# Three expert feed-forwards: block 0's tokens and two weight splits made in the attention's last batch, its output projection behind expert 0

**Trace summary.** One profiled execution on the slowest core, in us unless ns is written; L12 is line 12 of the kernel. 1 busy time (PEld: TensorE's weight loads), 2 busy tenths in 40 slices (PEclk: granted clock), 3 DMA queues, 4 the chain that ended last, 5 costly groups with the idle time before them and its releaser, 6 DMA issues.

```text
span 1917.7 us, 38917 instructions
## 1 busy us (share of the span) xinstructions
PE 1748.5 (91%) x14476; PEld 1181.0 (62%) x14476; DVE 1147.9 (60%) x3394; ACT 1084.6 (57%) x2172; POOL 589.4 (31%) x1171
## 2 busy tenths in 40 slices
PE   5999955799988999989999999979998999889997
PEld 2555524455557889864444455548884555479997
DVE  5788837588863322246777656636657888533443
ACT  1788831388874444437777755533334888644442
POOL 4344211333312221313333344323343443122221
PEclk9999977699998999989999999969997999989999
DMA  4444200454410000203323144300022554000000
GB/s 139 134 123 126 76 17 1 137 168 140 128 36 7 1 1 1 64 25 119 105 86 100 40 119 137 90 1 1 1 66 90 170 158 126 1 1 7 6 7 6
DMA packets 114854, 132.38 MB, mean 69 GB/s; under 512 B 14934, under 2 KB 78700, under 8 KB 114668
## 3 DMA queue, kind: packets, MB, share of 16 engines
q1 hardware_dynamic: 114668, 129.90, 22.2%
HBM read 83.45 MB, written 46.40 MB: 68 GB/s over the span
## 4 chain that ended last, share of the span: by engine, by line
PE 80%; DVE 7%; ACT 5%; issue 5%; POOL 1%; DMA 0%; SPq 0%; POOLq 0%; DVEq 0%
PE ps_s L1383 15%; PE ps_av L1134 13%; PE ps_s L1092 12%; PE ps_t L1361 10%; PE ps_t L1107 4%; PE ps_s L1361 4%; PE ps_t L1118 3%; DVE mx L1517 3%; ACT prob L878 2%; PE ps_m L1142 2%; PE ps_m L1176 2%; PE ps_m L1190 2%; PE ps_m L1182 2%; PE ps_m L1169 1%; PE ps_t L1120 1%
## 5 line engine op out<-in xcount | busy, mean ns | idle before, releaser
L878 ACT ACTIVATE prob<-ps_t 128x512 f32<-128x512 f32 (+1 forms) x1152 | 616.5, 586 | 164.4 <-PE ps_t L1107 156.5
L1517 DVE TENSOR_REDUCE mx<-ps_s 128x1 f32<-128x512 f32 x752 | 477.5, 683 | 107.6 <-PE ps_s L1092 106.1
L1092 PE MATMUL ps_s<-kst,qst 32*128 32x512 f32 (+2 forms) x1248 | 370.0, 482 | 32.1 <-DVE mx L1517 18.9
L1383 PEld LDWEIGHTS ps_s<-w_ffn,prob 128*128 128x128 f32 x2688 | 313.9, 192 | 9.9 <-issue 1.2
L1383 PE MATMUL ps_s<-w_ffn,prob 128*128 128x128 f32 x2688 | 319.3, 276 | 0.0
L1107 PE MATMUL ps_t<-qmx,kst 32*128 32x256 f32 (+1 forms) x2304 | 305.9, 333 | 6.1 <-ACT prob L878 6.1
L1134 PE MATMUL ps_av<-prob,vaug 128*32 128x256 f32 (+1 forms) x4608 | 307.1, 385 | 2.7 <-ACT avs L919 2.7
L1092 PEld LDWEIGHTS ps_s<-kst,qst 32*128 32x128 f32 x1248 | 158.9, 189 | 221.5 <-issue 92.7
L1032 ACT ACTIVATE prob<-ps_t,b1c 128x512 f32<-128x512 f32 x204 | 125.3, 685 | 239.0 <-PE ps_t L1361 239.0
L1761 DVE SCALAR_TENSOR_TENSOR avs<-ps_s,comb,avs 128x128 f32<-128x128 f32 x336 | 94.7, 345 | 256.2 <-PE ps_s L1383 256.2
L803 POOL TENSOR_TENSOR kst<-w_ffn,kst 128x512 fp32r<-128x512 f32 x88 | 112.0, 1274 | 310.0 <-ACT kst L1008 310.0
(11 more groups left out here) (227 smaller groups left out, 2290.1 us busy)
## 6 DMA issues: line engine op xcount, KB each, us to landing
kst<-k_parts SPq DMA_DIRECT2D x128, 256.0 KB, 3.4
qst<-q_parts SPq DMA_DIRECT2D x160, 128.0 KB, 3.7
k_parts<-k_hi SPq DMA_DIRECT2D x64, 256.0 KB, 3.0
q_parts<-q_hi SPq DMA_DIRECT2D x80, 128.0 KB, 2.4
ctxT<-in_ctxT SPq DMA_DIRECT2D x32, 256.0 KB, 2.7
k_parts<-k_lo SPq DMA_DIRECT2D x32, 256.0 KB, 3.3
q_parts<-q_lo SPq DMA_DIRECT2D x40, 128.0 KB, 2.4
w_ffn<-in_F_w SPq DMA_DIRECT2D x18, 256.0 KB, 3.3
```

Of the source, the lines that this page charges most:

```text
L878: nc.scalar.activation(row[:, S * kt:S * kt + w], ps_t[TURN[unit(ph, g, n) % 8]][:, 0:w], ACT.Exp).then_inc(sig["exp_done"], 1)
L1092: pe.matmul(dst, qst[p][strip, g, q * 128:(q + 1) * 128], kst[p][strip, g, 0:nk], start=True, stop=True).then_inc(sig["s_ready"], 1)
L1383: mm = pe.matmul(dst, h[:, c, 128 * q:128 * (q + 1)], w2c, start=(c == 0 and not bias), stop=(c == nc_h - 1))
L1517: dve.tensor_reduce(mx[:, buf, i:i + 1], src, AX.X, ALU.max, negate=True).then_inc(sig["max_done"], 1)
```

**Starting point.**

| what | value |
|---|---|
| time, median of 3 | 1923.28 us |
| the profiled execution's own time | 1919.51 us |
| its span | 1917.7 us |
| TensorE matmul, busy | 1748.5 us (91%) |
| VectorE, busy | 1147.9 us (60%) |
| ScalarE, busy | 1084.6 us (57%) |
| GpSimd, busy | 589.4 us (31%) |
| chain that ended last, TensorE's share | 80% |
| mean granted clock of TensorE | 0.952 |

**Reference program.**

```python
x = x + _L0_xattn_ref(_layernorm(x), ctx_1024, ...)    # phase A0, 16 heads of 8
x = x + _L0_ffn_ref(_layernorm(x), ...)                # F0, quantised
x = x + _L1_xattn_ref(_layernorm(x), ctx_1024, ...)    # A1
x = x + _L1_ffn_ref(_layernorm(x), ...)                # F1: 8 experts and a shared one
x = x + _L2_xattn_ref(_layernorm(x), ctx_1024, ...)    # A2
x = x + _L2_ffn_ref(_layernorm(x), ...)                # AS (self-attention), then F2
x = x + _L3_xattn_ref(ctx_1024, ctx_1024, _layernorm(x), ...)   # A3
x = x + _L3_ffn_ref(_layernorm(x), ...)                # F3: 8 experts

# an expert feed-forward (F1; F3 has no shared expert, F2 has silu(x w1) * (x w2))
logits = xf @ gate_w + gate_b
top_w, top_i = jax.lax.top_k(logits, K)                # K = 2
gw = jax.nn.softmax(top_w, axis=-1)
combine = (gw[:, :, None] * jax.nn.one_hot(top_i, E)).sum(axis=1)
for e in range(E):
    h = jax.nn.gelu(xf @ w1[e] + b1[e], approximate=False)
    out = out + combine[:, e:e + 1] * (h @ w2[e] + b2[e])
```

**Patch.** In the last batch element of A1, AS and A3 the engines now also do the start of the feed-forward that follows: VectorE normalises block 0 at the start of group 2, ScalarE copies the high weights of expert 0 (group 2) and 1 (group 3) and the tokens (group 3), TensorE turns the tokens at the start of group 3, GpSimd makes the low parts. Behind the last element's values TensorE runs expert 0's first product, then the two transposes of the sums, expert 1's first product, the next transpose, the gate, expert 0's second product and the output projection. VectorE takes the last residual and its statistics behind the gates of block 0, and GpSimd the power behind a later weight split. `xf` and `acc` get buffers of their own, the second transpose of the sums goes to `ps_av`, and the extra pair of weight buffers is now that of expert 0.

```diff
+NEXT_FFN = {"A1": "F1", "AS": "F2", "A3": "F3"}
+BEHIND = {f: a for a, f in NEXT_FFN.items()}
...
-        xf = avs[:, 0:2, :].rearrange("p g (q d) -> p (g q) d", d=D)
-        acc = avs[:, 2:4, :].rearrange("p g (q d) -> p (g q) d", d=D)
+        xf = sb("xf", [128, TB, D])
+        acc = sb("acc", [128, TB, D])
...
-        w_third = sb("w_third", [128, 2, SK], F32R)
-        w_parts = [(kst[1][:, 0, :], kst[1][:, 1, :]), (kst[1][:, 2, :], kst[1][:, 3, :]), (w_third[:, 0, :], w_third[:, 1, :])]
+        w_first = sb("w_first", [128, 2, SK], F32R)
+        w_parts = [(w_first[:, 0, :], w_first[:, 1, :]), (kst[1][:, 0, :], kst[1][:, 1, :]), (kst[1][:, 2, :], kst[1][:, 3, :])]
...
+        def turned_in(what, ph, bt):
+            return ps_av if what == "AVT1" and ph in NEXT_FFN and bt.b == B - 1 else ps_m
...
 # GpSimd
+                        if last and ph in NEXT_FFN:
+                            if g == 2:
+                                pool.wait_ge(w_in[NEXT_FFN[ph]], W_PARTS[NEXT_FFN[ph]] * 16)
+                                low_weights(NEXT_FFN[ph], 0, 0)
+                            if g == 3:
+                                low_weights(NEXT_FFN[ph], 0, 1)
+                                low_tokens(NEXT_FFN[ph], 0)
...
+                        if blk == 0 and e == turn + 1:
+                            result_power(BEHIND[ph], Batch(B - 1))
...
 # ScalarE
+                                if last and ph in NEXT_FFN:
+                                    if (g, k, half) == (2, 0, 0):
+                                        act.wait_ge(w_in[NEXT_FFN[ph]], W_PARTS[NEXT_FFN[ph]] * 16)
+                                        high_weights(NEXT_FFN[ph], 0)
+                                    elif (g, k, half) == (3, 0, 0):
+                                        high_weights(NEXT_FFN[ph], 1)
+                                    elif (g, k, half) == (3, 0, 1):
+                                        read_block(NEXT_FFN[ph], 0)
...
-                act.wait_ge(w_in[ph], W_PARTS[ph] * 16)
-                wait(act, "x_new", cnt.start("x_new", ph))
-                for e in range(turn):
-                    high_weights(e)
+                if turn == 3:
+                    high_weights(ph, 2)
...
 # TensorE
+                                if last and ph in NEXT_FFN and (g, k, half) == (3, 0, 0):
+                                    take_misc("fxt_read", cnt.at("fxt_read", NEXT_FFN[ph], 0))
+                                    turn_block(NEXT_FFN[ph], 0)
...
-                    for what in ("AVT0", "AVT1", "ONT", "O"):
-                        misc(what, ph, end)
+                    if ph == "A0":
+                        for what in ("AVT0", "AVT1", "ONT", "O"):
+                            misc(what, ph, end)
+                    else:
+                        nph = NEXT_FFN[ph]
+                        pe.wait_ge(w_in[nph], W_PARTS[nph] * 16)
+                        wait(pe, "max_done", cnt.start("max_done", nph))
+                        wait(pe, "exp_done", cnt.start("exp_done", nph))
+                        wait(pe, "fxt_read", cnt.at("fxt_read", nph, 0))
+                        first_product(nph, 0, 0)
+                        misc("AVT0", ph, end)
+                        misc("AVT1", ph, end)
+                        first_product(nph, 0, 1)
+                        misc("ONT", ph, end)
+                        gate_product(nph, 0)
+                        second_product(nph, 0, 0, 0)
+                        misc("O", ph, end)
...
 # VectorE
+                                if last and ph in NEXT_FFN and (g, k, half) == (2, 0, 0):
+                                    norm(NEXT_FFN[ph], 0)
...
+                    if blk == 0:
+                        last_result(BEHIND[ph])
...
-                wait(dve, "x_new", cnt.start("x_new", ph))
-                wait(dve, "rstd_done", cnt.start("rstd_done", ph))
-                norm(0)
```

More of the change, by code:

```diff
@@ L409, in first_weights, with normed @@
             return w_ffn[:, 512 * e:512 * (e + 1)].rearrange("p (t f) -> p t f", t=2)
+        def normed(ph, blk):
+            att = BEHIND[ph]
+            return cnt.at("rstd_done", att, 2 * blk + 1, cnt.per[att]["rstd_done"] - 1)
         def halves(buf):
@@ L928, in widen_bias, with read_block, high_weights @@
                     nc.scalar.activation(bv_wide[:, :], ident[:, :], ACT.Identity, bias=b_att[ph][:, 2:3], scale=0.0).then_inc(bv_widened, 1)
+            def read_block(ph, blk):
+                wait(act, "fxt_ready", cnt.at("fxt_ready", ph, blk))
+                wait(act, "h_ready", cnt.at("h_ready", ph, blk, -1))
+                for dst in (x_hi, xfT):
+                    if ph == "F2":
+                        ins = nc.scalar.activation(dst[:, :], ps_m[:, :], ACT.Identity, bias=ln_cols[:, 3:4], scale=ln_cols[:, 2:3])
+                    else:
+                        ins = nc.scalar.activation(dst[:, :], ps_m[:, :], ACT.Copy)
+                ins.then_inc(sig["fxt_read"], 1)
+            def high_weights(ph, e):
+                nc.scalar.activation(halves(w_parts[e % turns(ph)[1]][0]), first_weights(ph, e), ACT.Copy).then_inc(sig["wh_done"], 1)
             def attention(ph):
@@ L1019, in body @@
                 def body(blk, last):
-                    read_block(ph, blk)
+                    if blk:
+                        read_block(ph, blk)
                     for e in range(ne):
@@ L1034, in body @@
                             wait(act, "h_ready", cnt.at("h_ready", ph, blk, 4 * e + 3))
-                            high_weights((e + turn) % ne)
+                            high_weights(ph, (e + turn) % ne)
+                        if blk == 0 and e == 0:
+                            misc("ONT", BEHIND[ph], Batch(B - 1))
                         if e == (0 if ph == "F2" else 1):
@@ L1225, in lead, with turn_block, first_product @@
                         scores(ph, b0, i // 8, i % 8)
+            def turn_block(ph, blk):
+                wait(pe, "xn_done", cnt.at("xn_done", ph, blk))
+                for q in range(TB):
+                    mm = pe.transpose(ps_m[:, 128 * q:128 * (q + 1)], xf[:, q, :], ident[:, :])
+                mm.then_inc(sig["fxt_ready"], 1)
+            def first_product(ph, blk, e):
+                w_hi, w_lo = w_parts[e % turns(ph)[1]]
+                wait(pe, "wl_done", cnt.at("wl_done", ph, blk, e))
+                for n, (w, x) in enumerate(((w_lo, x_hi), (w_hi, x_hi), (w_hi, x_lo))):
+                    if e == 0 and n == 2:
+                        wait(pe, "xl_done", cnt.at("xl_done", ph, blk))
+                    for c in range(4):
+                        if n == 0:
+                            name, at, back = ("h_done", 4 * e + c, 4) if ph != "F2" else (("h_done", "g_done")[c // 2], 2 * e + c % 2, 2)
+                            wait(pe, name, cnt.at(name, ph, blk, at) - back)
+                        mm = pe.matmul(ps_h[c][:, :], w[:, 128 * c:128 * (c + 1)], x[:, :], start=(n == 0), stop=(n == 2))
+                        if n == 2:
+                            mm.then_inc(sig["h_ready"], 1)
@@ new lines, in second_product @@
+            def second_product(ph, blk, n, e):
+                nc_h = 2 if ph == "F2" else 4
+                w2_at = {"F1": 4608, "F2": 4096, "F3": 4096}[ph]
+                wait(pe, "acc_done", cnt.at("acc_done", ph, blk, n) - (1 if n == 0 and ph != "F2" else 2))
+                bias = n == E
+                if bias:
+                    wait(pe, "ct_read", cnt.at("ct_read", ph, blk))
+                if e is not None:
+                    name, at = ("g_done", 2 * e + 1) if ph == "F2" else ("h_done", 4 * e + 3)
+                    wait(pe, name, cnt.at(name, ph, blk, at))
+                    h = prob[:, e % 2, :, :].rearrange("p j s -> p (j s)")[:, 0:2048].rearrange("p (c s) -> p c s", c=4)
+                for q in range(TB):
+                    dst = ps_s[n % 2][:, 128 * q:128 * (q + 1)]
+                    if bias:
+                        mm = pe.matmul(dst, combT[:, 128 * q:128 * (q + 1)] if ph == "F1" else combT[0:E, 128 * q:128 * (q + 1)],
+                                       b2r[:, :] if ph == "F1" else b2r[0:E, :], start=True, stop=e is None)
+                    for c in range(nc_h if e is not None else 0):
+                        w2c = w_ffn[:, w2_at + 128 * (nc_h * e + c):w2_at + 128 * (nc_h * e + c + 1)]
+                        mm = pe.matmul(dst, h[:, c, 128 * q:128 * (q + 1)], w2c,
+                                       start=(c == 0 and not bias), stop=(c == nc_h - 1))
+                mm.then_inc(sig["y_ready"], 1)
@@ L1227, in attention, with gate_product @@
+            def gate_product(ph, blk):
+                wait(pe, "lg_read", cnt.at("lg_read", ph, blk) - 1)
+                for q in range(TB):
+                    mm = pe.matmul(ps_av[:, E * q:E * (q + 1)], xfT[:, 128 * q:128 * (q + 1)], gate[:, ("F1", "F2", "F3").index(ph), :], start=True, stop=True)
+                mm.then_inc(sig["lg_ready"], 1)
```

(46 more changed lines are left out.)

52 lines of the change are left out of this document (23 added, 29 removed).

**Predicted.** The prediction took TensorE to be waiting on a serial chain at three seams between attention and feed-forward. Its terms, -30.4 - 2 + 4.5 + 1.8 = -26 us, gave 1897 us, range 1889 to 1907.

**Outcome.** Change in run time: -1.7%.

The changed kernel takes 1884.05 us, the median of four executions (1880.93 to 1905.59), against 1922.85 us for the kernel before, measured beside it. The ratio is 0.9831 (95% interval 0.9802 to 0.9859): 27 to 38 us faster. The profiled execution took 1882.85 us, its span is 1880.7 us against 1917.7 us before. Most of the width of the interval is one execution: 1880.93, 1882.85, 1885.25 and 1905.59 us had mean granted clocks of 0.963, 0.962, 0.959 and 0.946.

The account below looks back on a forecast made before the run.

Parts of the forecast that it names:

- idle time at the three seams: Before F1, F2 and F3, TensorE idles 10.25 + 10.83 + 9.29 = 30.4 us; nearly all should be filled.
- the chain: At each seam, serial steps from turn and divide to normalise and copy, said to handle the last two batch elements.
- The copies: Four weight and token copies in the last batch's final groups, 2.3 us per seam on ScalarE; cost 4.5 us in all.
- The small waits: TensorE waits at the early token transpose and between laced products: 0.6 us a seam, 1.8 in all.
- The clock term: With no pause at the seams, the higher granted clock gives about 2 us more over the three seams.
- the first three matmuls behind the pause: First matmuls behind each seam, at the seams' granted clock of 0.62, 0.63 and 0.60: 1.65 us for three.
- the long wait: TensorE's largest single wait in the seam, 6.47 us, for the normalised tokens.
- The road to a slower kernel: Clock stays at 0.6 through most of one expert block: 30 us, ending near 1927 us; slower by over 0.2%: 0.03.

**What of the forecast held, and why the gain was larger.**

The forecast was 1897 us with a range of 1889 to 1907, made of four terms: idle time at the three seams between attention and expert feed-forward, -30.4 us; a higher granted clock there, -2; copies moved onto ScalarE in the attention's last batch element, +4.5; new small waits, +1.8. The kernel went from 1922.85 to 1884.05 us, 39 us less by the medians, 27 to 38 by the interval of the ratio (0.9802 to 0.9859), 37.0 us between the profiled spans. The ratio itself, 0.9831, puts it at 1891 us from the 1923.28 us of before, inside the range; the median lies 5 us below the range.

**The main cause of the gain is the one forecast: TensorE no longer stands still at the seams.** Counted over the same matmuls, from the last exponential of the last but one batch element to the first activation of expert 2, its idle time fell from 37.6 to 11.1 us, by 26.4 us of the 37. The forecast for idle time and what it costs to remove it was -30.4 + 4.5 + 1.8 = -24.1 us; this held within 2.3 us. With the early preparation kept and the four steps of the attention's end put back in a row ahead of the first product, the kernel took 1896.14 us, against 1920.32 us of the kernel before beside it: of the gain, the early tokens and weights carry some 20 us, the lacing 10 to 12, and about 4 are the shorter blocks told below, which this kernel shares. The forecast called the chain one over the last two batch elements; it is one over the last element alone, and no term hangs on it.

**The copies cost ScalarE less than forecast.** The last exponential of the attention came later by 1.2, 1.5 and 0.9 us, 3.6 in all instead of 4.5. Of the 6.9 us of copies about half went into idle time that ScalarE had there.

**The small waits are uneven.** The forecast had 0.6 us a seam. Before F2 TensorE waits 2.9 us for VectorE's products of silu with its partner, and the idle time of that seam is 5.7 us, where the other two have 2.7.

**The clock term was mis-sized: 2 us were put down, and in the profiled executions the same matmuls took 6.3 us less at the seams.** The step that missed is the one that sized the clock's part from the first three matmuls behind the pause (1.65 us, and 0.97 in the changed kernel, which is 2.0 us over three seams). In the kernel before, half clock took in the output projection ahead of the long wait (1.19 us, 0.61 in the changed kernel), the token transpose (1.08 and 0.66 us) and most of the first product. The changed kernel with the 64 bytes taken out that are told below ran the whole seam before F1 at a granted clock of 1.00, with TensorE busy for 39.01 us, against 41.25 in the kernel before: 2.2 us in that seam, where the forecast had 0.7.

Part of the 6.3 us is luck, for and against. The clock also falls ahead of a seam, while the last values still run: 32 of them then take some 3.6 us instead of 1.93, and the seam is 2.7 to 2.9 us longer. That happened before F3 in the profiled execution of the kernel before and before F1 in that of the changed kernel, so in the sum the two nearly cancel. One by one they mislead: busy time rose by 0.5 us before F1 and fell by 5.5 us before F3. These falls do not follow the order of the work: the kernel before with 64 bytes more in `rsum` had none before F3, and the changed kernel with the 64 bytes taken out had one there.

Filling part of the pauses with transposes of no use, the chain left as it was, brought the seams from 0.88, 0.69 and 0.82 to 0.94, 0.82 and 0.88 and the kernel to 1921.95 us, ratio 1.0008 (0.9998 to 1.0017). It left a pause of 3.42 us, behind which the matmuls ran at half clock again, and half clock appeared in other phases. So faster matmuls came with the pauses gone, not with filler in them, and the size differs from execution to execution; why the clock fell in one phase in one execution and elsewhere in the next was not settled. The Trainium skill, "TensorE: Matmul & The Clock Gate", under "What's actually happening", says that the throttled state is the default and that activity lifts it. The traces agree at the seams: three first matmuls take 1.65 us behind a pause and 0.97 us without one. They do not agree everywhere: the kernel before with the wide `rsum` fell to half clock in AS after TensorE had been busy for 18.74 of 20 us.

**One term was missing: the pace of matmuls, 4.2 us.** The change widened `rsum` by 64 bytes per partition, and so moved everything allocated behind it. First-product matmuls with low tokens and weights in `kst` start every 227 ns instead of every 233.5, and all three feed-forwards have shorter blocks: 61.56, 38.98 and 54.12 us instead of 61.87, 39.34 and 54.50, four blocks each. The kernel before with the wide `rsum` alone shows 227 ns, with `xf` and `acc` in their own buffers alone it shows 233.5 ns, and the changed kernel with the 64 bytes taken out shows 233 ns again and takes 1890.66 us. By the step from block to block the 64 bytes are worth 3.2 us in the changed kernel. The rest of the 4.2 us, 1.0 us, stays in F2 and F3 when the 64 bytes are taken out, and not in F1. That fits the experts of F2 and F3 whose weights moved from `kst` to the extra buffer, which has the faster pace in every kernel run here; that part was not taken out by itself.

**The road to a slower kernel**, a clock that falls in the denser stretch and stays low for an expert block, was not taken in the seams. It exists, though: the kernel before with the wide `rsum` ran 45 us of AS at 0.51 in one execution and took 1930.97 us, and one execution of the changed kernel took 1905.59 us at a mean clock of 0.946; where the clock was low in that one is not known.

Between the profiled spans the 37.0 us are 26.4 of idle time, 6.3 of faster matmuls in the seams and 4.3 outside them. The last is not the pace alone: of the 4.2 us of pace a small part lies in the seams, 2 us are a shorter stretch between F1 and A2 at a higher clock, and the first block of F2 gives back some 1 us. Beside the forecast of -26.1 the differences are 2.3, 4.3 and 4.3 us, 10.9 in all.

**What to carry to other kernels.**

Where one stage ends in a serial chain over its last items, look at which items the next stage begins with: if they were finished long ago, prepare them inside the last batch, where engines have slack, and lace the chain's steps between the first large products. Price a pause of TensorE as its length and, beside it, all the matmuls that run at half clock around it and not only the first few, read from rows at both levels of the clock. Compare two executions seam by seam only after looking where the clock fell in each, and over stretches with the same number of matmuls. When a change adds or resizes a buffer, compare the pace of matmuls in phases that it does not touch; a few bytes there can look like a gain or a loss of the change.

**What the runs showed of the hardware.**

- The place of the operands sets the pace of 128 x 128 by 512 matmuls: with low tokens 227 ns from start to start or 233.5 ns, over a whole first product 2.59 or 2.65 us, changed by moving all tensors behind one point by 64 bytes and not by 4096. Weight loads of 0.19 us run beside matmuls of 0.39 us here. The Trainium skill, "TensorE: Matmul & The Clock Gate", under "Step-by-step: what each phase is for", says that loading the next weights takes nothing from the running matmul's reads; no run here measures what a load takes from a matmul, but with the same loads and matmuls the pace differs by 2 to 3% with the places of the tensors. Which pair of tensors it is, and which distances are good, was not tried.
- Executions of one kernel differ by when the granted clock falls. The kernel before with the wide `rsum` ran from 1906.98 us (mean clock 0.958) to 1927.76 us (0.944) in twelve executions and took 1930.97 us (0.940) in another, the changed kernel from 1880.93 us (0.963) to 1905.59 us (0.946), while 36 executions of the kernel before stayed within 1918.19 to 1924.36 us.
- A stretch of 45 us in AS at 0.51 kept TensorE busy for 44.56 us. The work done in it was less: 255 matmuls, against 392 in the same stretch of the kernel before. In the 20 us before it the clock was 1.00 and TensorE busy for 18.74 us.
- The granted clock also fell to half with no pause of TensorE over 0.7 us in the 13 us before: the last values took 3.55 us before F1 in the changed kernel and 3.64 before F3 in the kernel before, instead of 1.93.
